# The experts' third layer with features on rows, by pairs of batches, and a slice stage whose long reciprocal is cut in two

**Profile.** The page is one execution under the profiler, slowest core; times in us unless marked ns, Lnnn a source line. Parts: engine busy times, 40 slices in busy tenths (PEclk is TensorE's granted clock), DMA queues, the critical chain, the costliest instruction groups (busy, mean ns, idle before and its releaser), DMA issues. The chain is left out here.

```text
span 6644.9 us, 215158 instructions
## 1 busy us (share of the span) xinstructions
PE 6350.1 (96%) x87944; PEld 4260.1 (64%) x87944; DVE 5576.5 (84%) x7453; ACT 5273.0 (79%) x5165; POOL 325.8 (5%) x373
## 2 busy tenths in 40 slices
PE   8869999999999999999999999999999978899999
PEld 7746666666666666666666666666666645455557
DVE  3369999999999999999999999999999967455555
ACT  2259998998999899989998998999899957455553
POOL 0011111000000000000000000000000000000000
PEclk8979999999999999999999999999999978899998
DMA  2111110110111011101110110111011100000000
GB/s 67 30 39 36 42 37 24 37 42 28 33 40 40 24 36 41 39 24 37 41 35 26 36 43 26 33 41 40 24 34 42 39 5 1 8 29 29 30 29 8
DMA packets 111263, 215.32 MB, mean 32 GB/s; under 512 B 19916, under 2 KB 32784, under 8 KB 109778
## 3 DMA queue, kind: packets, MB, share of 16 engines
q1 hardware_dynamic: 106446, 188.41, 9.4%
q0 software_dynamic: 576, 9.44, 0.4%
q10 hardware_dynamic: 3278, 3.44, 0.2%
HBM read 175.18 MB, written 21.36 MB: 30 GB/s over the span
## 5 line engine op out<-in xcount | busy, mean ns | idle before, releaser
L1371 PE MATMUL l_score<-l_unit,l_sel 128*32 128x288 f32 x67584 | 4301.0, 408 | 66.6 <-DVE l_unit L1087 34.8
L1218 ACT ACTIVATE l_unit<-l_q,l_xdup 128x2304 f32<-128x2304 f32 x1920 | 4118.0, 2208 | 106.3 <-PE l_score L1371 70.4
L1371 PEld LDWEIGHTS l_score<-l_unit,l_sel 128*32 128x32 f32 x67584 | 2800.5, 109 | 1419.0 <-issue 344.7
L1087 DVE TENSOR_SCALAR l_unit<-l_q,l_xdup 128x2304 f32<-128x2304 f32 x2304 | 3233.1, 1411 | 58.8 <-PE l_score L1371 55.9
L1129 DVE SCALAR_TENSOR_TENSOR l_wide_acc<-l_row,l_minus_k,l_wide_acc 128x576 f32<-128x576 f32 x1512 | 1219.0, 809 | 0.0
L2202 DVE TENSOR_REDUCE mq_mx<-mq_wide 128x1 f32<-128x576 f32 (+1 forms) x320 | 240.3, 751 | 229.9 <-PE mq_wide L2377 229.7
L951 POOL TENSOR_TENSOR l_vbs<-l_vb,l_bvb 128x64 f32<-128x64 f32 x288 | 220.2, 765 | 3659.4 <-PE l_score L1395 3520.8
L1242 ACT ACTIVATE l_e<-l_e,l_vb 128x576 f32<-128x576 f32 x288 | 222.9, 774 | 181.8 <-DVE l_e L1140 167.8
L2296 ACT ACTIVATE mq_p<-mq_wide,mq_nmx 128x576 f32<-128x576 f32 (+1 forms) x320 | 233.7, 735 | 118.8 <-DVE mq_nmx L2204 118.8
L1250 ACT COPY l_at<-l_turn 128x512 f32<-128x512 f32 x288 | 166.5, 578 | 164.3 <-PE l_score L1395 143.7
L1170 DVE COPY l_at<-l_score 64x128 f32<-64x128 f32 x288 | 80.3, 279 | 161.8 <-PE l_score L1395 143.4
(11 more groups left out here) (386 smaller groups left out, 4322.7 us busy)
## 6 DMA issues: line engine op xcount, KB each, us to landing
l_row<-q_scratch SPq DMA_DIRECT2D x512, 288.0 KB
q_scratch<-l_signed_q SPq DMA_DIRECT2D x72, 144.0 KB, 4.1
fno_w_modes<-in_f_modes POOLq DMA_DIRECT2D x4, 2304.0 KB, 9.6
ta_cr<-ctx_scratch SPq DMA_DIRECT2D x8, 1152.0 KB, 5.3
ctx_scratch<-ta_c_out SPq DMA_DIRECT2D x8, 1024.0 KB, 4.3
fno_lhs<-fno_spec SPq DMA_DIRECT2D x32, 72.0 KB, 2.2
fno_lhs<-fno_spec ACTq DMA_DIRECT2D x32, 72.0 KB, 2.3
ctx_scratch<-ta_c_out SPq DMA_DIRECT2D x8, 128.0 KB, 4.2
```

What stands on the lines that cost most here:

```text
L1087: nc.vector.tensor_scalar(unit[:, (KEYS * p + g) % RING, :, :].rearrange("p a t -> p (a t)"), q[:].rearrange("p a t -> p (a t)"), xdup[:, ...
L1218: nc.scalar.activation(unit[:, (KEYS * p + g) % RING, :, :].rearrange("p a t -> p (a t)"), q[:].rearrange("p a t -> p (a t)"), ACT.Relu, b ...
L1371: last = mm(score[32 * j:32 * j + 32, 2 * (p % 3) + half, 0:288], sel[:, j, 15 - g:47 - g], unit[:, (KEYS * p + g) % RING, j, 288 * half:2 ...
```

**Starting point.**

- runs: 6620.84 us median of 3 (6618.68 to 6645.21)
- profiled execution: 6646.94 us, span 6644.9 us
- PE, PEld, DVE, ACT busy over the span: 6350.1, 4260.1, 5576.5, 5273.0 us
- slice stage, 5470 to 5690 us: PE, DVE, ACT busy, granted clock: 181.40, 145.07, 151.56 us, 0.82
- experts' stage, 6460 to 6645 us: PE, DVE, ACT busy, granted clock: 168.29, 86.89, 61.81 us, 0.81
- stretch 6400 to 6450 us, attention before the experts: PE busy of 50 us, granted clock: 49.82 us, 1.00
- five transposes of a batch's tokens in the experts' stage (L2777, at 6569.76 us): 0.78 us

**Computes.**

```python
# slices (B = 8 batches, 8 heads, 64 slices g, 64 features c)
slice_weights = softmax((x_mid @ W_slice + b_slice) / temp)            # b h n g
slice_norm  = slice_weights.sum(axis=2)                                # b h g
slice_token = einsum('bhnc,bhng->bhgc', fx_mid, slice_weights) / (slice_norm[..., None] + 1e-5)
# ... attention among the slices, back to tokens ...

# experts, per token (4 experts, the best 2 count)
h = relu(einsum('baf,efh->ebah', x, eW1) + eb1)                        # 64 -> 128
h = relu(einsum('ebah,ehg->ebag', h, eW2) + eb2)                       # 128 -> 64
all_out = einsum('ebag,ego->ebao', h, eW3) + eb3                       # 64 -> 64
shared  = relu(relu(x @ sW1 + sb1) @ sW2 + sb2) @ sW3 + sb3            # 64 -> 64 -> 128 -> 64
gates = softmax(x @ gW + gb); topv, topi = top_k(gates, 2); topw = softmax(topv)
out = x_residual + shared + sum(topw * all_out[topi])
```

**Modification.** In the slice stage the reciprocal is taken in two halves of 256 columns, the first in step r = 0, the second in r = 1 together with the copy and the product; everything of the batch behind it moves one step later. In the experts' stage the gates (1 for the shared part, 4 experts) are transposed by chunks to 5 rows x 576 tokens, in the ring, ahead of the second layer; a matmul with a constant 0/1 matrix spreads each expert's gate over its 64 rows; DVE multiplies the second layer's output (two experts to 128 rows) by it. The third layer then sums shared part, experts and biases in PSUM, features on rows, two batches side by side on 2 x 64 rows; ACT copies the sum, PE transposes it back, DVE adds it to the residual. The product with the gates and the sum over experts on DVE are gone. A pair's third layer runs within the batch that follows the pair; the last one's at the end.

```diff
+            def norms_inverse(b, half):
+                at_half = slice(256 * half, 256 * half + 256)
+                if half == 0:
+                    v.wait_ge(s_pool, 5 * b + 5)
+                    nc.vector.tensor_scalar(norm[S:128, :], pool_bank[S:128, b % 2, :], 1e-5, None, ALU.add).then_inc(s_norm, 1)
+                    v.wait_ge(s_norm, b + 1)
+                nc.vector.reciprocal(rnorm[S:128, at_half], norm[S:128, at_half]).then_inc(s_rnorm, 1)
             def slices(b):
-                nc.vector.reciprocal(rnorm[S:128, :], norm[S:128, :]).then_inc(s_rnorm, 1)
-                v.wait_ge(s_rnorm, b + 1)
+                v.wait_ge(s_rnorm, 2 * b + 2)
                 nc.vector.tensor_copy(rnorm[0:S, :], rnorm[S:128, :]).then_inc(s_moved, 1)
...
                     if r == 0:
+                        norms_inverse(b, 0)
+                    if r == 1:
+                        norms_inverse(b, 1)
                         slices(b)
...
-            def mix(b):
-                for c in range(5):
-                    ...
-                    nc.vector.tensor_tensor(m, src, tw[0:r, b % 2, c, :, None].broadcast_to([r, 5, S]), ALU.mult).then_inc(s_ev, 1)
-                    v.wait_ge(*emptied(("out", b, c)))
-                    nc.vector.tensor_reduce(msum[0:r, c, :], m.rearrange("p e f -> p f e"), AX, ALU.add).then_inc(s_mix, 1)
+            def gate_hidden(b):
+                for y in range(2):
+                    v.wait_ge(*full(("spread", b, y)))
+                    v.wait_ge(*emptied(("pair", b, y)))
+                    ...
+                    nc.vector.tensor_tensor(halves(gated[:, b % 2, y, :]), halves(g2[:, y, :]), bank_of(("spread", b, y))[:, :, 0:288], ALU.mult).then_inc(s_ev, 1)
+            def added(P):
+                v.wait_ge(*full(("back", P)))
+                ...    # residual += src, for the four full chunks and the last one
...
+            def summed(P):      # ACT
+                nc.scalar.copy(halves(z[:]), bank_of(("out", P))[:, :, 0:288]).then_inc(s_ea, 1)
...
+            def total(P):       # PE
+                pe.wait_ge(*emptied(("spread", 2 * P + 1, 1)))
+                out = fill("out", P)
+                for a in range(2):
+                    at = slice(288 * a, 288 * a + 288)
+                    parts = [(tail.sw3[:], h2[:, :, at]), (tail.w3[:, 0:S], gated[:, :, 0, at]), (tail.w3[:, S:2 * S], gated[:, :, 1, at]), (tail.b3[:], twt[:, :, at])]
+                    for n, (lhs, rhs) in enumerate(parts):
+                        for k in range(2):
+                            i = mm(out[64 * k:64 * k + 64, a, 0:288], lhs, rhs[:, k], start=(n == 0), stop=(n == 3), tile_position=(0, 64 * k), skip_group_check=True)
+                i.then_inc(s_full, 1)
+            def turn_back(P):   # PE
+                for c in range(5):
+                    i = turn(out[0:r, c // 4, 128 * (c % 4):128 * (c % 4) + 128], z[:, 128 * c:128 * c + r], ident[:])
...
                 layer(("e1", b, 0), tail.w1[:, 0:128], x_in, 128)
+                if b >= 2 and b % 2 == 0:
+                    total(b // 2 - 1)
...
                 layer(("shared2", b), tail.sw2[:], h1[:], 128)
+                if b >= 2 and b % 2 == 0:
+                    turn_back(b // 2 - 1)
                 for x in (2, 3):
                     layer(("e1", b, x), tail.w1[:, 128 * x:128 * x + 128], x_in, 128)
+                pe.wait_ge(s_tw, b + 1)
+                out = fill("tw", b)
+                for c in range(5):
+                    i = turn(out[0:5, c // 4, 128 * (c % 4):128 * (c % 4) + r], tw[0:r, b % 2, c, :], ident[0:r, 0:r])
                 for y in range(2):   # ... second layer, pair by pair, as before ...
...
-                pe.wait_ge(s_tw, b + 1)
-                turn(gates_t[0:25, 0:128], tw[:, b % 2].rearrange("p c e -> p (c e)"), ident[:]).then_inc(s_tf, 1)
                 if b + 1 < B:
                     gate(b + 1)
-                for c in range(5):
-                    mm(out[0:r, 0, 0:S], h2[:, tok], tail.sw3[:], start=True, stop=False)
-                    mm(out[0:r, 0, 0:S], twt[:, b % 2, 0:r], tail.b3[:, S * c:S * c + S], start=False, stop=True)
-                    for y in range(2):
-                        i = mm(out[0:r, 0, 64 + 128 * y:192 + 128 * y], g2[:, y, tok], tail.w3[:, 128 * y:128 * y + 128], start=True, stop=True)
+                for y in range(2):
+                    layer(("spread", b, y), tail.spread[:, 128 * y:128 * y + 128], twt[:, b % 2, :], 128)
+            total(B // 2 - 1)
+            turn_back(B // 2 - 1)
```

More of the change, by code:

```diff
@@ L1647, in slice_stage @@
     LAG = 2
-    END = CHUNKS + 14
+    END = CHUNKS + 15
     RING = 6
     def at(s):
-        return [(b, s - 5 * b - 7) for b in range(B) if 0 <= s - 5 * b - 7 <= 5]
+        return [(b, s - 5 * b - 7) for b in range(B) if 0 <= s - 5 * b - 7 <= 6]
     def pair_at(s):
-        return [(P, s - 10 * P - 18) for P in range(PAIRS) if 0 <= s - 10 * P - 18 <= 5]
+        return [(P, s - 10 * P - 19) for P in range(PAIRS) if 0 <= s - 10 * P - 19 <= 5]
     fills, owner = [], []
@@ L1663, in slice_stage @@
         for b, r in at(s):
-            fills += {1: [("u", b), ("vo", b)], 2: [("score", b)], 4: [("turn_a", b)], 5: [("ow", b)]}.get(r, [])
+            fills += {2: [("u", b), ("vo", b)], 3: [("score", b)], 5: [("turn_a", b)], 6: [("ow", b)]}.get(r, [])
         for P, q in pair_at(s):
@@ L1823, in _ @@
                     if r == 0:
+                        norms_inverse(b, 0)
+                    if r == 1:
+                        norms_inverse(b, 1)
                         slices(b)
-                    if r == 2:
+                    if r == 3:
                         att_centre(b)
-                    if r == 3:
+                    if r == 4:
                         att_divide(b)
@@ L1870, in _ @@
                     k = b % 2
-                    if r == 1:
+                    if r == 2:
                         if b >= 2:
@@ L1876, in _ @@
                         take(("vo", b), vo[:, k, :], bank_of(("vo", b))[0:S, :])
-                    if r == 4:
+                    if r == 5:
                         if b >= 2:
@@ L1880, in _ @@
                         take(("turn_a", b), att_t[:, k, :], bank_of(("turn_a", b))[0:S, :])
-                    if r == 5:
+                    if r == 6:
                         if b >= 2:
@@ L2455, in moe_layout @@
 def moe_layout(i):
-    f32 = np.float32
     a = {"e_sw1": padded(i["L1_ffn_sW1"]), "e_sw2": padded(i["L1_ffn_sW2"]), "e_sw3": i["L1_ffn_sW3"]}
@@ L2463, in moe_layout @@
     a["e_b2"] = np.asarray(i["L1_ffn_eb2"]).reshape(2, 128).T
[L2464 to L2468, removed]
-    for c in range(5):
-        b3[c, 0, c] = np.asarray(i["L1_ffn_sb3"])
-        b3[c, 1:, c] = np.asarray(i["L1_ffn_eb3"])
-    a["e_b3"] = b3.reshape(25, 5 * S)
+    a["e_w3"] = np.asarray(i["L1_ffn_eW3"]).reshape(2, 128, S).transpose(1, 0, 2).reshape(128, 2 * S)
+    a["e_b3"] = np.concatenate([np.asarray(i["L1_ffn_sb3"])[None], np.asarray(i["L1_ffn_eb3"])])
     a["e_gate"] = padded(np.concatenate([np.asarray(i["L1_ffn_gW"]), np.asarray(i["L1_ffn_gb"])[None]]))
@@ L2477, in moe_constants @@
 def moe_constants():
-    return {"c_before": np.broadcast_to(np.tril(np.ones((4, 4)), -1).reshape(1, 16), (128, 16)).astype(np.float32)}
+    spread = np.zeros((5, 4, S), np.float32)
+    for x in range(4):
+        spread[1 + x, x] = 1.0
+    return {"c_before": np.broadcast_to(np.tril(np.ones((4, 4)), -1).reshape(1, 16), (128, 16)).astype(np.float32),
+            "c_spread": spread.reshape(5, 256)}
 class Tail:
@@ L2501, in __init__ @@
         self.sb2 = sb("sb2", [128, 1]); self.w1 = sb("w1", [128, 512]); self.b1 = sb("b1", [128, 4]); self.w2 = sb("w2", [128, 256])
-        self.b2 = sb("b2", [128, 2]); self.w3 = sb("w3", [128, 256]); self.b3 = sb("b3", [25, 5 * S]); self.gate = sb("gate", [128, 4])
+        self.b2 = sb("b2", [128, 2]); self.w3 = sb("w3", [128, 2 * S]); self.b3 = sb("b3", [5, S]); self.spread = sb("spread", [5, 256]); self.gate = sb("gate", [128, 4])
         self.before = sb("before", [128, 16])
@@ L2506, in __init__ @@
                       (self.sb2, "e_sb2"), (self.b1, "e_b1"), (self.w2, "e_w2"), (self.b2, "e_b2"), (self.w3, "e_w3"), (self.b3, "e_b3"),
-                      (self.before, "c_before")]
+                      (self.spread, "c_spread"), (self.before, "c_before")]
         self.loads = [(t[:], d[name]) for t, name in self.loads]
@@ L2543, in moe_stage @@
             names += [("shared1", b), ("e1", b, 0)]
+        if b >= 2 and b % 2 == 0:
+            names.append(("out", b // 2 - 1))
         if b + 1 < B:
@@ L2546, in moe_stage @@
         if b >= 0:
-            names += [("e1", b, 1), ("shared2", b), ("e1", b, 2), ("e1", b, 3), ("pair", b, 0), ("pair", b, 1)]
+            names += [("e1", b, 1), ("shared2", b)]
+            if b >= 2 and b % 2 == 0:
+                names.append(("back", b // 2 - 1))
```

(86 more changed lines are left out.)

3 lines of the change are left out of this document (removed).

**Predicted.** The prediction took ACT's exponentials to pace the slice stage, except behind the long reciprocal, and PE to bound the experts' stage; 6620.84 less 17 less 20 gave about 6584 us, range 6560 to 6604 us.

**After the run.** New time over old: 1.002, so close to no change.

| | before | after |
|---|---|---|
| median of 14 runs | 6641.2 us (6618.68 to 6653.02) | 6650.18 us (6645.01 to 6655.71) |
| ratio after to before | | 1.002, 95% interval 1.001 to 1.0029 |
| profiled execution's span | 6644.9 us | 6647.8 us |
| slice stage, from its first logits to the first scores of the last attention | 249.8 us | 243.0 us |
| last attention, from its first scores to its last | 736.3 us | 736.3 us |

The change made the kernel 9 us slower by the medians, 0.2% by the ratio; 6584 us had been forecast, with a range of 6560 to 6604 us. The slice stage gained, the experts' stage lost more. The 6620.84 us from which the prediction started was the median of three runs; over fourteen the kernel before takes 6641.2 us.

The account below looks back on a forecast made before the run.

Parts of the forecast that it names:

- the experts' stage gain 20 us: Experts' stage, bound by PE: 22 us gained over eight batches, about 2 us lost at the end, net 20 us.
- the old third layer: Experts' stage: it repeats its chunk every 2.09 us, so five chunks hold PE for about 10.3 us per batch.
- the new wait for the gates: Experts' stage, ahead of the second layer: about 1.4 us of the 4.2 us gained per batch are given back.
- the layers that both kernels share: Experts' stage, layers outside the replaced third layer: the sum gave them no change in PE time.
- the new third layer: Experts' stage: spread layers, summing matmuls and transposes together hold PE for about 6.1 us per batch.
- the forecast gain: Whole kernel: 17 us from the slice stage plus 20 us from the experts' stage.
- halving the reciprocal: Slice stage: two steps of about 1.7 us give ACT back 2.4 of 3.29 us in 7 batches, 17 us.
- eight exponentials cover most of each: Slice stage: ACT's eight exponentials hide most of each half reciprocal of about 1.7 us on DVE.
- PE's old wait at the second layer: Experts' stage: PE waited 0.74 us there anyway, so some of the new wait for the gates replaces it.
- The forecast's losing case: Experts' stage: half clock and 2 us gate waits lose about 20 us, slice stage gains 8; kernel near 6632 us.

**Why the prediction was wrong.**

**The main cause.** The forecast had the experts' stage gain 20 us. The slice change alone took 0.9983 of the time before and the whole change 1.002, so the experts' part cost about 25 us. Three terms of its sum failed: the old third layer, taken at 82 us, held PE for 66.6; the new wait for the gates, taken at 11 us, lengthened PE's idle time by 16.1; and the layers that both kernels share, taken as unchanged, took PE 10.8 us longer. So the new third layer asks less of PE, but two losses eat the gain. PE stands still for 17.3 us waiting for the gates, which it now needs ahead of the second layer. And the layers that both kernels share run at half clock for 42.8 us instead of 22.5 in the traces: 7.4 us of these lie on the second layer, behind the waits for the gates, and most of the other new ones on the layers behind the matmuls that spread the gates, which contract over 5 rows. With the gates transposed after the second layer the kernel took 6628.3 us instead of 6650.2; with the spread contracted over 128 rows, 123 of them zeros, 6637.6; with both 6613.0, 0.9964 of the kernel before. Together that is 37.2 of the 46 us by which the changed kernel missed the forecast gain (6650.2 against 6641.2 less 37). A part of it is not a loss undone but new gain: with both, the shared layers take PE 90.9 us, and 96.6 us in the kernel before.

**The slice stage: mechanism right, size too large.** The forecast was that halving the reciprocal of 3.35 us would give back 2.4 of the 3.29 us that ACT waited, in seven batches, 17 us. The stage fell from 249.8 to 243.0 us in the traces, and the slice change alone took 0.9983 of the time before, about 11 us. The step that failed is "eight exponentials cover most of each". In one batch ACT's wait of 3.29 us became three, of 0.67, 1.00 and 1.37 us. In the two steps with a half DVE has more to do than the reciprocal: with the addition of 1e-5 or the copy and the product, the division of another chunk and the next maximum it is busy for 4.20 and 4.41 us, and ACT's exponentials and copies for only 3.39 and 3.22. The 0.67 us come a step earlier, where the batch's work moved by one step has put the softmax of the slices' attention (0.68, 0.20 and 0.68 us of DVE) right ahead of the first half. Over the stage the waits for the maxima fell by 8.6 us.

**The old third layer was over-sized.** The forecast took a chunk of 128 tokens at 2.09 us, five chunks at 10.3 us, hence 82 us for eight batches. That was a period at half clock. In the same trace, and within a single batch, a chunk begins 1.28 us after the one before it at full clock (granted 1.00 from 6577.8 to 6579.7 us) and 2.08 us after it at half (0.50 from 6580.7 to 6586.7). Timeline of the kernel before, the first matmuls of four chunks in a row, and the first layer of the next batch:

```profile
6577.85 0.43 PE L2831 MATMUL me_wide<-ta_sw,me_h 128*128 128x64 f32 x2
6579.13 0.33 PE L2831 MATMUL me_wide<-ta_sw,me_h 128*128 128x64 f32 x2
...
6580.70 0.53 PE L2831 MATMUL me_wide<-ta_sw,me_h 128*128 128x64 f32 x2
6582.78 0.53 PE L2831 MATMUL me_wide<-ta_sw,me_h 128*128 128x64 f32 x2
...
6586.72 2.13 PE L2769 MATMUL me_wide<-xt,ta_sw 128*64 128x288 f32 x4
```

With its gates it took 66.6 us, 42.0 of them at half clock, so the new layer's 47.6 us saved PE 19.0 us, not 33. By an estimate at full clock throughout, the old one would be 66.6 - 42.0 / 2 = 45.6 us and the new one 47.6 - 10.2 / 2 = 42.5 us: at equal clock the new layer saves 3 us. The other 16 us are low clock that went with the old layer, and 10.8 us came back on the layers around the new one.

**The new third layer was sized right.** 6.1 us per batch were forecast, 49 us; it took 47.6, some of it at half clock.

**The wait for the gates was under-sized.** It was seen, with the right chain of 3.8 us from the first exponential to the finished weights and the right shortage of about 2.2 us per batch (17.3 / 8 = 2.16), but then 0.74 us per batch were taken off for PE's old wait at the second layer, which left 11 us. That credit was read from a single row: over the whole stage PE had waited there for 1.8 us. Idle time grew by 16.1 us. Leaving the ranking of the experts out of the chain, with the order kept, cut the wait to 5.7 us. In three batches the addition to the residual (0.69 and 0.27 us of DVE) also stood between the gates and the bank that their transposes need, which the forecast had not seen.

**The clock was named and looked for in the wrong place.** The forecast's losing case had the spread and summing matmuls themselves at half clock throughout. The new layer mostly ran at the full one (10.2 of 47.6 us at half); what ran slow were the first layers of the next batch, right behind the spread, 2.18 and 2.29 us instead of 1.18 and 1.24, and the second layer behind the waits for the gates. The first of these was slow in the kernel before as well (2.13 us at 6586.72), behind the old third layer, which had most of the half-clock time itself; new is that the slow stretch reaches further. Half-clock times are of one trace each, and they vary: the same old code of the experts' stage had 46.2 and 64.5 us in two traces, and with the spread over 5 rows they fell to 31.2 us with the ranking left out and to 31.3 with the gate matmuls moved. The clock of all runs points the same way as the traces, though: the mean granted clock of a run lay between 0.971 and 0.973 over 5 rows and between 0.973 and 0.976 over 128; with the gates transposed later it lay between 0.972 and 0.974, and between 0.975 and 0.977.

The Trainium skill, page "TensorE: Matmul & The Clock Gate", Part 1 on the HAM clock gate, says that the clock is set by how busy PE has been recently. This case agrees only in part: the second layer's half clock of 7.4 us stood behind PE's idle time and went with it, but with the same idle 19.7 us half-clock time went from 53.0 to 23.9 us when nothing but the rows contracted over changed. The same page of the Trainium skill, in its table "Why this matters for your kernels", puts a single matmul over 32 rows at the time of one over 128; here, at full clock, eight spread matmuls take 2.20 us over 5 rows and 2.21 over 128, so the trace agrees on the instruction, and the cost shows up behind it.

**The base was a lucky sample.** The kernel before ran between 6618.7 and 6653.0 us, the changed one between 6645.0 and 6655.7. Of the runs of the kernel before, those near 6623 us carry a mean granted clock of 0.972 to 0.974, those near 6649 us 0.970 to 0.971. The three runs behind the forecast had their median at the fast end, 20 us under the later one. Against 6641 us the forecast gain of 37 us, 6604 us, would still have been wrong.

**What to carry to other kernels.**

Read the granted clock in the very stretch whose period goes into a sum: a period at half clock made the old code look dearer than it was (2.09 us for a chunk, 1.28 at full clock), and part of the slow time moved to its neighbours when the code went. When a reordering asks for a value earlier, set the whole chain that makes it, with what stands behind it on its engine, against the work left to cover it; moving the use behind 2.2 us of matmuls brought back 21.9 us. Where a matmul contracts over a few rows only, filling the rest with zeros is a cheap trial: here it took no instruction more per batch and gave 12.6 us.

**What the runs showed of the hardware that was not expected.**

- The rows that the spread matmuls contract over changed the granted clock. Sixty-four of them over 128 rows instead of 5, with equal order, columns and waits, took the half-clock time of the stage from 53.0 to 23.9 us, and with the waits gone from 50.3 to 8.2 us; the kernel gained 12.6 and 15.3 us. Why less is granted behind the matmuls over 5 rows is not shown, nor whether it is their data or their weights, since both have 128 rows in the trial.
- Whether the two losses depend on each other is not shown. In single traces, moving the gates later cut half-clock time from 23.9 to 8.2 us with the spread on 128 rows, and only from 53.0 to 50.3 us on 5 rows. The times fit a plain sum: 21.9 and 12.6 us apart, 37.2 together.
- A reciprocal of 64x512 takes 3.35 us and each half of 64x256 takes 1.75 us, while a DVE product of 128x512 takes 0.69 us.
